# A message-passing kernel whose block loop makes four blocks a turn in place of two

## The chip, the cores and the metric

The kernel runs on one core of a Trainium2 chip. The metric is the device time of one execution in microseconds (us). A core has five engines, each with its own instruction stream: TensorE (PE in the profile; its weight loads are PEld), VectorE (DVE), ScalarE (ACT), GpSimd (POOL) and SyncE (SP), which here only issues DMAs. They meet at semaphores: `wait_ge` holds an engine's stream until a count is reached, `then_inc` raises one.

## The reference

A weighted graph layer on 3,125 nodes with 256 features and 50,000 edges sorted by `dst`, then five layers of mean aggregation with a residual, each part followed by a layer norm:

```python
def reference(x, src, dst, edge_weight, L0_gnn_W, L0_gnn_b, L1_gnn_W):
    h = segment_sum(edge_weight[:, None] * x[dst], src, 3125)   # layer 0 sums over dst, into src
    x = _layernorm(x + h @ L0_gnn_W.T + L0_gnn_b)
    deg = maximum(segment_sum(ones, dst, 3125), 1)
    out = x
    for _ in range(5):
        agg = segment_sum(out[src], dst, 3125) / deg[:, None]
        out = relu((0.1 * x + 0.9 * agg) @ L1_gnn_W)
    return _layernorm(x + out)
```

The graph is the same in all layers, so the kernel builds it once as a dense matrix and multiplies with that.

## The kernel before, in words

Three stages follow each other. The first, to about 65 us, loads the edges, sorts out which edges belong to which window, and multiplies x with the first weight (`turn_item`, `multiply_item`). The second, the edge stage, builds the matrix and does layer 0. The third runs the five layers as matmuls against the matrix (L1034) and the norms.

The change is in the edge stage. The 3,125 nodes, as `dst` of the edges, are cut into NB = 25 blocks of 128, a block into WPB = 8 windows of 16 nodes. A window's edges come in chunks of 128, two chunks to a step; every window has a first step, and a register loop (`all_steps`, L285) runs the further ones, a number that is known only at run time. For one step GpSimd subtracts the window's number from the chunk's values (`scal`, L439); VectorE makes one-hot rows of it (`lo_rows` L732, `key_rows` L734, and at L738 the low part of the weights for one chunk); ScalarE scales the rows by the weight (L528, L531); TensorE multiplies rows with keys into two PSUM tiles, counts and weights (L938, L941, L944). When a window is done ScalarE copies both out (`wadj` L541, `adj` L544) and VectorE writes the remainder of the weights (`weights_lo`, L720).

Layer 0 is interleaved. SyncE turns a block's `wadj` with transposing DMAs, eight pieces to a block, and waits for TensorE between them. In each window TensorE also multiplies one piece of the block before or the one before that (`multiply_piece`, L961), and VectorE adds the result to h (`add_piece`, L747). Two windows are in flight: TensorE's product of a window needs the PSUM side that the window two before it has left, and the row tiles of the two sides alternate.

Every engine walks the blocks in its own copy of the same loop. Blocks 0 and 1 are written out. Then `Fori(1, NB // 2)` runs 11 turns, each with the code of two blocks, even and odd, because `wadj` and some offsets alternate; block 24, which is short, is written out behind it. The loops are L562 on ScalarE, L767 on VectorE, L978 on TensorE; GpSimd has a loop over single blocks (L451) and SyncE's code is all written out. A block begins with `load_block` (L276), which reads the block's step bounds into registers. An engine comes from the last window of block 3, 5, ..., 21 to the first of the next by a jump back, which is ten times, and from block 2, 4, ..., 22 to the next without one. `wadj_place_free` (L555) keeps ScalarE from writing a `wadj` slot that is still being turned, and `adj_spilled` (L567) keeps it from the place where the first two blocks' counts were parked until they are saved.

In the built program, with the load and the multiply of a matmul counted as two and jumps to the next instruction left out, the body of this loop has 426 instructions on VectorE, 289 on ScalarE and 877 on TensorE. Behind the loop TensorE has 9,167.

Of the kernel before, what the change touches and what calls it, by code (L numbers as in the profile page):

```python
# [4 lines left out]
def gnn_resnorm_kernel(  # L5
# [28 lines left out]
    NB = -(-N // P)  # L34
# [3 lines left out]
    WPB = P // WIN  # L38
# [47 lines left out]
    AWAY = 19  # L86
# [3 lines left out]

    PIECES = [range(0, 4)] + [range(i, i + 3) for i in range(4, NB, 3)]
    SLOTS = 4
    assert PIECES[-1][-1] == NB - 1 and len(PIECES) == WPB == 2 * SLOTS
    at[0] = (adj_end + 31) // 32 * 32
    z_start = at[0]
# [112 lines left out]
    def sem(name):  # L208
        return nc.alloc_semaphore(name)
# [27 lines left out]
    adj_spilled, adj_back = sem("adj_spilled"), sem("adj_back")  # L237
# [69 lines left out]
    with nc.Block() as block:  # L307
# [197 lines left out]
        def _(act):  # L505
# [42 lines left out]
            def block_windows(d, place_, slot, n):  # L548
                windows = load_block(act, regs, d)
                for k in range(n):  # L550
                    pair, side = d * (WPB // 2) + k // 2, k % 2
                    copy_window(place_, slot, k, pair, side, windows[k][0])
                    weight_rows(pair + side, 1 - side, windows[k])
# [3 lines left out]
                act.wait_ge(wadj_free, count(wadj_free, d - 1))  # L557

            weight_rows(0, 0, load_first(act, regs))
            for d in range(2):  # L560
                block_windows(d, AWAY + d, d, WPB)
            with act.Fori(1, NB // 2) as two:  # L562
                for s in range(2):
                    d = two * 2 + s
                    wadj_place_free(d)
                    if s == 1:
                        act.wait_ge(adj_spilled, 16)  # L567
                    block_windows(d, d, s, WPB)
            wadj_place_free(NB - 1)
            block_windows(NB - 1, NB - 1, 0, NWU - (NB - 1) * WPB)  # L570

# [45 lines left out]
        def _(dve):  # L617
# [133 lines left out]
            def block_windows(d, slot, n, before):  # L751
                windows = load_block(dve, regs, d)
                for k in range(n):
                    pair, side = d * (WPB // 2) + k // 2, k % 2
                    onehot_steps(pair + side, 1 - side, windows[k])
                    weights_lo(d * WPB + k, slot, k * WIN, side)


                    if k >= 3 and before >= 1:
                        add_piece(d - 1, k - 3)  # L760
                    elif k < 3 and before >= 2:
                        add_piece(d - 2, k + 5)

            onehot_steps(0, 0, load_first(dve, regs))
            for d in range(2):
                block_windows(d, d, WPB, d)
            with dve.Fori(1, NB // 2) as two:  # L767
                for s in range(2):
                    block_windows(two * 2 + s, s, WPB, 2)
            n = NWU - (NB - 1) * WPB  # L770
            block_windows(NB - 1, 0, n, 2)
            for p in range(n - 3, WPB):
# [111 lines left out]
        def _(pe):  # L884
# [80 lines left out]
            def block_windows(d, n, before):  # L965
                windows = load_block(pe, regs, d)
                for k in range(n):
                    w = d * WPB + k
                    window_products(w + 1, d * (WPB // 2) + k // 2 + k % 2, 1 - k % 2, windows[k])
                    if k >= 2 and before >= 1:  # L970
                        multiply_piece(d - 1, k - 2)
                    elif k < 2 and before >= 2:
                        multiply_piece(d - 2, k + 6)

            window_products(0, 0, 0, load_first(pe, regs))
            for d in range(2):
                block_windows(d, WPB, d)
            with pe.Fori(1, NB // 2) as two:  # L978
                for s in range(2):
                    block_windows(two * 2 + s, WPB, 2)  # L980
            n = NWU - (NB - 1) * WPB
            block_windows(NB - 1, n, 2)
            for p in range(n - 2, WPB):
# [87 lines left out]
```

## Time and profile before

| | us |
|---|---|
| median of three runs | 1574.21 (1573.01 to 1575.94) |
| the profiled execution | 1575.55 |
| its span, first to last instruction | 1573.4 |
| TensorE matmuls busy | 1420.3 |
| VectorE busy | 963.2 |
| ScalarE busy | 592.7 |
| GpSimd busy | 170.1 |

The mean clock granted to TensorE over the span is 0.974 of full speed. In a row of the timeline the first number is the start in us from the span's beginning, the second the time taken, and the bracket at the end the time that the engine was idle before it and what it waited for; "issue" means that the profile shows nothing it waited for. A row of the waits has the engine and line that waited, what ended the wait, then the total in us, how often, and the longest. A row of windows has the stretch and its length, then busy us and the number of instructions of PE, PEld, DVE, ACT and POOL, then the granted clock, the mean busy share of the 16 DMA engines, and GB/s. A row of the DMA queues has the number of pieces, MB, and the share of the 16 engines' time; the kind "instruction" carries code.

### The profile page before, as it was taken

How to read it: one execution, taken by the hardware profiler on the slowest of the kernel's cores; microseconds unless marked ns; L12 is line 12 of the kernel's file. 1: busy time of each engine (PE TensorE's matmuls, PEld its weight loads, DVE VectorE, ACT ScalarE, POOL GpSimd, SP SyncE). 2: the span in 40 equal slices, each digit the busy share in tenths (PEclk: the TensorE clock that was granted, in tenths of full speed). 3: DMA queues.
4: the chain of work that ended last, by engine and by line, in shares of the span. 5: the costliest groups of instructions: out<-in, count | busy, mean ns of one | idle time of the engine just before them, and what ended most of it. 6: DMA issues, size and time to landing. Idle time of an engine off the chain costs nothing.

```text
span 1573.4 us, 32047 instructions
## 1 busy us (share of the span) xinstructions
PE 1420.3 (90%) x8398; PEld 798.8 (51%) x8399; DVE 963.2 (61%) x2947; ACT 592.7 (38%) x1667; POOL 170.1 (11%) x703
## 2 busy tenths in 40 slices
PE   3777999999999989988479999999999999999996
PEld 2422455555555555555344555555555555555553
DVE  6566899999999998988747675122222222223434
ACT  1567777777677766665131101111111111110000
POOL 2422222222211111111000000000000000000000
PEclk9999999999999999999579999999999999999998
DMA  3001232333333333435431000111110111121012
GB/s 107 1 0 23 76 62 55 59 60 64 68 67 74 75 72 71 78 72 93 129 117 36 24 23 20 36 35 36 36 36 18 36 36 36 36 111 42 20 36 99
DMA packets 195455, 85.59 MB, mean 54 GB/s; under 512 B 168175, under 2 KB 194019, under 8 KB 194950
## 3 DMA queue, kind: packets, MB, share of 16 engines
q1 hardware_dynamic: 195334, 84.25, 22.5%
q8 instruction: 43, 0.70, 0.2%
q14 instruction: 78, 0.64, 0.1%
HBM read 31.85 MB, written 11.40 MB: 27 GB/s over the span
## 4 chain that ended last, share of the span: by engine, by line
PE 68%; DVE 14%; issue 9%; ACT 5%; DVEq 1%; DMA 1%; ACTq 1%; POOLq 0%; POOL 0%; SPq 0%
PE ps L1034 41%; PE ps L941 5%; PE ps L1008 5%; PE ps L938 5%; PE ps L944 5%; PE ps L961 5%; DVE h L747 4%; DVE lo_rows L732 2%; DVE key_rows L734 2%; ACT lo_rows L528 2%; ACT wadj L541 1%; DVE lo_rows L738 1%; PE ps L474 1%; ACT adj L544 1%; DVE wadj L720 1%
## 5 line engine op out<-in xcount | busy, mean ns | idle before, releaser
L1034 PE MATMUL ps<-adj,xs 128*128 128x448 f16 x3500 | 677.8, 354 | 13.4 <-DVE xs L804 13.4
L1034 PEld LDWEIGHTS ps<-adj,xs 128*128 128x128 f16 x3500 | 343.9, 98 | 326.3 <-issue 18.1
L961 PE MATMUL ps<-y,wadjT 128*128 (+2 forms) x1875 | 246.4, 280 | 12.1 <-DMA wadjT<-wadj 3.3
L938 PE MATMUL ps<-key_rows,lo_rows 128*128 128x400 f16 x658 | 221.6, 337 | 36.7 <-DVE key_rows L734 30.3
L528 ACT ACTIVATE lo_rows<-lo_rows,scal 128x128 f16<-128x128 f16 x658 | 232.7, 398 | 43.0 <-DVE lo_rows L732 42.8
L941 PE MATMUL ps<-key_rows,lo_rows 128*128 128x400 f16 x658 | 222.6, 338 | 19.9 <-ACT lo_rows L528 11.0
L855 DVE TENSOR_TENSOR mean<-ps,inv 128x448 f32<-128x448 f32 x70 | 43.7, 624 | 310.2 <-PE ps L1034 306.4
L607 ACT ACTIVATE hT<-x0T 128x448 f16<-128x448 f32 x70 | 40.4, 577 | 488.3 <-DVE x0T L857 488.3
L944 PE MATMUL ps<-key_rows,lo_rows 128*128 128x400 f16 x658 | 221.4, 336 | 1.0
L961 PEld LDWEIGHTS ps<-y,wadjT 128*128 128x128 f16 (+1 forms) x1875 | 178.9, 100 | 82.8 <-issue 26.6
L747 DVE TENSOR_TENSOR h<-ps,h 128x512 f32<-128x512 f32 (+1 forms) x325 | 204.4, 658 | 10.5 <-PE ps L961 10.4
L734 DVE TENSOR_SCALAR key_rows<-iota_key,scal 128x400 f16<-128x400 f16 x658 | 207.3, 315 | 0.0
L732 DVE TENSOR_SCALAR lo_rows<-iota_lo,scal 128x128 f16<-128x128 f16 x658 | 162.1, 246 | 66.9 <-issue 26.0
L439 POOL TENSOR_TENSOR scal<-tab,win_key 128x4 f32 (+1 forms) x658 | 146.3, 225 | 521.4 <-ACT lo_rows L528 314.0
L541 ACT ACTIVATE wadj<-ps 128x400 f16<-128x400 f32 x196 | 98.6, 503 | 154.1 <-PE ps L944 154.1
L531 ACT ACTIVATE lo_rows<-lo_rows,scal 128x128 f16<-128x128 f16 x329 | 129.3, 393 | 0.0
L938 PEld LDWEIGHTS ps<-key_rows,lo_rows 128*128 128x128 f16 x658 | 64.3, 98 | 114.9 <-issue 47.3
L720 DVE TENSOR_TENSOR wadj<-ps,wadj 128x400 f16<-128x400 f32 x196 | 111.1, 567 | 9.9 <-ACT wadj L541 8.3
L941 PEld LDWEIGHTS ps<-key_rows,lo_rows 128*128 128x128 f16 x658 | 64.3, 98 | 96.7 <-ACT lo_rows L528 65.8
L869 DVE SCALAR_TENSOR_TENSOR xs<-ps,xs 128x256 f16<-128x256 f32 x100 | 42.4, 424 | 110.8 <-ACT xs L611 110.8
L544 ACT ACTIVATE adj<-ps 128x400 f32 (+1 forms) x196 | 97.7, 498 | 0.0
L1008 PE MATMUL ps<-w1s,hT 128*128 128x256 f16 x750 | 88.9, 275 | 3.9 <-DVE hT L863 3.8
(119 smaller groups left out, 689.2 us busy)
## 6 DMA issues: line engine op xcount, KB each, us to landing
x0T<-x0T_scratch SPq DMA_DIRECT2D x35, 448.0 KB, 3.9
inv<-inv_scratch SPq DMA_DIRECT2D x28, 224.0 KB, 3.9
wadjT<-wadj SPq DMA_TRANSPOSE x200, 2.7
x_scratch<-h SPq DMA_DIRECT2D x5, 640.0 KB, 2.9
x0T_scratch<-x0T_ring SPq DMA_DIRECT2D x25, 128.0 KB, 2.1
h<-x_scratch SPq DMA_DIRECT2D x1, 3200.0 KB, 10.3
h<-in_x SPq DMA_DIRECT2D x1, 3072.0 KB
adj_scratch<-adj SPq DMA_DIRECT2D x1, 1600.0 KB, 5.7
```

The lines of the kernel that those rows point to most:

```text
L439: nc.gpsimd.tensor_tensor(out=scal[:, s, q, :], in0=tab[:, chunk + q, :], in1=win_key[:, w, :], op=ALU.subtract).then_inc(scal_ready[s][q], 1)
L528: nc.scalar.activation(rows[:, q, 1, :], rows[:, q, 0, :], ACT.Copy, scale=scal[:, s, q, 2:3]).then_inc(wh_made[s][q], 1)
L531: nc.scalar.activation(rows[:, q, 2, :], rows[:, q, 0, :], ACT.Copy, scale=scal[:, s, q, 3:4]).then_inc(wl_made[s][q], 1)
L732: nc.vector.tensor_scalar(rows[:, q, 0, :], iota_lo[:], scal[:, s, q, 1:2], None, ALU.is_equal).then_inc(lo_made[s][q], 1)
L734: nc.vector.tensor_scalar(key_rows[s][:, q], iota_key[:], scal[:, s, q, 0:1], None, ALU.is_equal).then_inc(key_made[s][q], 1)
L747: nc.vector.tensor_tensor(out=h[:, 2 * q:2 * q + n, :], in0=ps[:, L0B + q % 4, 0:n * D].rearrange("p (b c) -> p b c", c=D), in1=h[:, 2 * q ...
L938: nc.tensor.matmul(ps[:, CNT + side, 0:NB * WIN], lo_rows[s][:, q, 0, :], keys, start=first, stop=True, skip_group_check=True)
L941: nc.tensor.matmul(ps[:, WGT + side, 0:NB * WIN], lo_rows[s][:, q, 1, :], keys, start=first, stop=True, skip_group_check=True)
L944: nc.tensor.matmul(ps[:, WGT + side, 0:NB * WIN], lo_rows[s][:, q, 2, :], keys, start=False, stop=True, skip_group_check=True).then_inc(ro ...
L961: last = nc.tensor.matmul(to, wadjT[p % SLOTS][0:rows, b - PIECES[p][0], a, :], y[0:rows, d * 2 + c, :], start=(n == 0), stop=(n == 2))
L1008: last = nc.tensor.matmul(ps[:, ZL + b % NZL, 0:D], hT[:, k, a, at_:at_ + P], w1s[:, k, c, :], start=(n == 0), stop=(n == 3 * KC - 1))
L1034: last = nc.tensor.matmul(ps[:, AGG + n % 2 * 2 + k, 0:GW], xs[:, layer % 2, b, c, k * P:(k + 1) * P], adj[:, g * GH:(g + 1) * GH, b, :], ...
```

## The change

On each of the three engines the loop takes `TURN` = 4 blocks a turn instead of two, and blocks 0 to 3 are written out ahead of it. The loop then has five turns, for blocks 4 to 23, and the jumps back are those after blocks 7, 11, 15 and 19. No operation on data is added or taken away. GpSimd and SyncE are as before. ScalarE's wait for `adj_spilled`, which stood in every odd block of the loop, stands once ahead of it.

```diff
--- before.py
+++ after.py
@@ -90,6 +90,9 @@
 
     PIECES = [range(0, 4)] + [range(i, i + 3) for i in range(4, NB, 3)]
     SLOTS = 4
+
+    TURN = 4
+    assert (NB - 1) % TURN == 0 and TURN % 2 == 0
     assert PIECES[-1][-1] == NB - 1 and len(PIECES) == WPB == 2 * SLOTS
     at[0] = (adj_end + 31) // 32 * 32
     z_start = at[0]
@@ -557,15 +560,16 @@
                 act.wait_ge(wadj_free, count(wadj_free, d - 1))
 
             weight_rows(0, 0, load_first(act, regs))
-            for d in range(2):
-                block_windows(d, AWAY + d, d, WPB)
-            with act.Fori(1, NB // 2) as two:
-                for s in range(2):
-                    d = two * 2 + s
+            for d in range(TURN):
+                if d >= 2:
                     wadj_place_free(d)
-                    if s == 1:
-                        act.wait_ge(adj_spilled, 16)
-                    block_windows(d, d, s, WPB)
+                block_windows(d, AWAY + d if d < 2 else d, d % 2, WPB)
+            act.wait_ge(adj_spilled, 16)
+            with act.Fori(1, NB // TURN) as turn:
+                for s in range(TURN):
+                    d = turn * TURN + s
+                    wadj_place_free(d)
+                    block_windows(d, d, s % 2, WPB)
             wadj_place_free(NB - 1)
             block_windows(NB - 1, NB - 1, 0, NWU - (NB - 1) * WPB)
 
@@ -762,11 +766,11 @@
                         add_piece(d - 2, k + 5)
 
             onehot_steps(0, 0, load_first(dve, regs))
-            for d in range(2):
-                block_windows(d, d, WPB, d)
-            with dve.Fori(1, NB // 2) as two:
-                for s in range(2):
-                    block_windows(two * 2 + s, s, WPB, 2)
+            for d in range(TURN):
+                block_windows(d, d % 2, WPB, min(d, 2))
+            with dve.Fori(1, NB // TURN) as turn:
+                for s in range(TURN):
+                    block_windows(turn * TURN + s, s % 2, WPB, 2)
             n = NWU - (NB - 1) * WPB
             block_windows(NB - 1, 0, n, 2)
             for p in range(n - 3, WPB):
@@ -973,11 +977,11 @@
                         multiply_piece(d - 2, k + 6)
 
             window_products(0, 0, 0, load_first(pe, regs))
-            for d in range(2):
-                block_windows(d, WPB, d)
-            with pe.Fori(1, NB // 2) as two:
-                for s in range(2):
-                    block_windows(two * 2 + s, WPB, 2)
+            for d in range(TURN):
+                block_windows(d, WPB, min(d, 2))
+            with pe.Fori(1, NB // TURN) as turn:
+                for s in range(TURN):
+                    block_windows(turn * TURN + s, WPB, 2)
             n = NWU - (NB - 1) * WPB
             block_windows(NB - 1, n, 2)
             for p in range(n - 2, WPB):
```

In the built program the bodies now have 850 instructions on VectorE, 574 on ScalarE and 1,749 on TensorE. VectorE at the end of block 3 before: the last add, then the jump back.

```order
L720 TENSOR_TENSOR wadj1_54<-ps,wadj1_54 128x25x16
L746 REGISTER_ALU
L747 TENSOR_TENSOR h_52<-ps,h_52 128x512
L746 REGISTER_ALU
L747 TENSOR_TENSOR h_52<-ps,h_52 128x512
L767 REGISTER_ALU
L767 COMPARE_AND_BRANCH
```

The same place after the change; all lines are three or four further down, and the unconditional branch leads to the very next instruction, the loop's head.

```order
L724 TENSOR_TENSOR wadj1_54<-ps,wadj1_54 128x25x16
L751 TENSOR_TENSOR h_52<-ps,h_52 128x512 x2
L771 UNCONDITIONAL_BRANCH
L771 ISA
L283 TENSOR_LOAD bounds_57
L270 ISA
```

The conditional branch of L767 is gone from here; inside the new body, between its second and third block, the adds are followed by the next block's bounds in the same way:

```order
L724 TENSOR_TENSOR wadj1_54<-ps,wadj1_54 128x25x16
L750 REGISTER_ALU
L751 TENSOR_TENSOR h_52<-ps,h_52 128x512
L750 REGISTER_ALU
L751 TENSOR_TENSOR h_52<-ps,h_52 128x512
L280 ISA
L283 TENSOR_LOAD bounds_57
```

TensorE at the end of its loop body before, where the products of an old block (`y`, `wadjT`) are followed by the jump:

```order
L958 REGISTER_ALU
L961 MATMUL ps<-y_50,wadjT1_63 128x256 x6
L958 REGISTER_ALU
L961 MATMUL ps<-y_50,wadjT1_63 128x256 x3
L978 REGISTER_ALU
L978 COMPARE_AND_BRANCH
```

And after, between the first and the second pair of blocks in the new body, where no jump stands any more:

```order
L962 REGISTER_ALU
L965 MATMUL ps<-y_50,wadjT1_63 128x256 x6
L962 REGISTER_ALU
L965 MATMUL ps<-y_50,wadjT1_63 128x256 x3
L280 ISA
L283 TENSOR_LOAD bounds_57
```

Only the jump has gone; the operations around it stand in the same order.

## Rows read from the trace of the kernel before

**Rows 1.** Windows, 240 to 280 us: busy us (instructions), clock, DMA share, GB/s

```profile
240.00:280.00 40.00, 37.55 (x238) 21.28 (x237) 36.88 (x141) 29.55 (x90) 10.97 (x46) 1.00 0.31 59
```

**Rows 2.** Waits of the whole span: us in total, times, longest us

```profile
DVE lo_rows L732 <- issue: 26.0, 12, 2.9
```

**Rows 3.** Timeline, VectorE at two block ends: start us, us, operation, idle before

```profile
216.03 0.55 DVE L720 TENSOR_TENSOR wadj<-ps,wadj 128x400 f16<-128x400 f32 x1
...
217.71 0.23 DVE L732 TENSOR_SCALAR lo_rows<-iota_lo,scal 128x128 f16<-128x128 f16 x1
...
219.62 0.56 DVE L720 TENSOR_TENSOR wadj<-ps,wadj 128x400 f16<-128x400 f32 x1
...
243.80 0.56 DVE L720 TENSOR_TENSOR wadj<-ps,wadj 128x400 f16<-128x400 f32 x1
244.28 1.28 DVE L747 TENSOR_TENSOR h<-ps,h 128x512 f32<-128x512 f32 x2
248.15 0.25 DVE L732 TENSOR_SCALAR lo_rows<-iota_lo,scal 128x128 f16<-128x128 f16 x1 [2.58 <-issue]
```

**Rows 4.** Timeline, VectorE after five later jumps back

```profile
305.29 0.25 DVE L732 TENSOR_SCALAR lo_rows<-iota_lo,scal 128x128 f16<-128x128 f16 x1 [2.50 <-issue]
...
411.25 0.25 DVE L732 TENSOR_SCALAR lo_rows<-iota_lo,scal 128x128 f16<-128x128 f16 x1 [2.52 <-issue]
...
506.21 0.25 DVE L732 TENSOR_SCALAR lo_rows<-iota_lo,scal 128x128 f16<-128x128 f16 x1 [2.60 <-issue]
...
597.06 0.25 DVE L732 TENSOR_SCALAR lo_rows<-iota_lo,scal 128x128 f16<-128x128 f16 x1 [2.78 <-issue]
...
685.40 0.25 DVE L732 TENSOR_SCALAR lo_rows<-iota_lo,scal 128x128 f16<-128x128 f16 x1 [2.88 <-issue]
```

**Rows 5.** Windows, blocks 3, 4, 9, 10, 12, 13, 17 and 18

```profile
219.62:250.06 30.44, 28.39 (x178) 15.89 (x177) 27.17 (x102) 22.69 (x69) 8.08 (x32) 1.00 0.32 62
250.06:276.76 26.70, 25.69 (x166) 14.90 (x165) 26.70 (x103) 19.70 (x61) 7.96 (x32) 1.00 0.29 55
386.27:413.17 26.90, 23.93 (x153) 13.45 (x152) 23.27 (x83) 18.89 (x56) 5.51 (x26) 1.00 0.38 69
413.17:436.50 23.33, 21.75 (x144) 12.77 (x144) 22.98 (x82) 16.99 (x51) 5.06 (x25) 1.00 0.33 63
461.48:482.81 21.33, 19.95 (x132) 11.83 (x132) 21.08 (x72) 15.14 (x45) 4.08 (x18) 1.00 0.32 62
482.81:507.17 24.36, 21.54 (x141) 12.19 (x138) 21.28 (x73) 16.79 (x49) 4.50 (x22) 1.00 0.45 83
575.25:598.97 23.72, 20.07 (x132) 11.60 (x130) 20.40 (x67) 15.96 (x46) 4.33 (x20) 0.99 0.48 85
598.97:620.38 21.41, 20.42 (x128) 11.78 (x127) 20.21 (x67) 14.33 (x42) 3.46 (x19) 0.94 0.35 68
```

**Rows 6.** Waits of VectorE from 192 to 361 us

```profile
DVE lo_rows L732 <- PE ps L944: 2.7, 7, 1.2
```

**Rows 7.** Timeline, TensorE and ScalarE at the first jump back

```profile
247.33 0.38 PE L961 MATMUL ps<-y,wadjT 128*128 x2
248.69 0.34 PE L938 MATMUL ps<-key_rows,lo_rows 128*128 128x400 f16 x1 [0.97 <-DVE key_rows L734]
...
246.77 0.50 ACT L541 ACTIVATE wadj<-ps 128x400 f16<-128x400 f32 x1 [0.90 <-PE ps L944]
...
248.43 0.40 ACT L528 ACTIVATE lo_rows<-lo_rows,scal 128x128 f16<-128x128 f16 x1 [0.77 <-DVE lo_rows L732]
```

**Rows 8.** Windows, four us after the jump back at 597

```profile
598.00:602.00 4.00, 3.98 (x16) 1.95 (x16) 3.09 (x13) 1.79 (x7) 0.60 (x2) 0.57 0.08 16
```

**Rows 9.** DMA queues from 188 to 249 us: packets, MB, share of 16 engines

```profile
q8 instruction: 4, 0.07, 0.5%
```

**Rows 10.** DMA queues from 249 to 727 us

```profile
q14 instruction: 50, 0.41, 0.3%
```

**Rows 11.** DMA queues from 727 us on

```profile
q8 instruction: 35, 0.57, 0.3%
```

## The prediction

> **What bounds the kernel now.** I read the waits first, then the timeline of VectorE around its longest idle times, then windows cut at the blocks, and last the DMA queues. The edge stage (blocks 0 to 24, about 65 to 760 us) is shared by TensorE and VectorE: from 240 to 280 us they are busy 37.55 and 36.88 of 40 us [rows 1]. VectorE's idle time there is almost all of one kind: `lo_rows` at L732 waits for nothing that the profile shows, 12 times, 26.0 us in all, 2.9 at most [rows 2]. Ten of those twelve stand at the same place in the program. Inside a turn, between blocks 2 and 3, VectorE goes from the last window's add straight on: L732 follows at 217.71 with no idle, and from one `wadj` at L720 to the next 3.59 us pass (216.03 to 219.62). At the end of the turn, with the same work, L720 and the adds at 243.80 and 244.28 are followed by 2.58 us of nothing before L732 at 248.15 [rows 3]. So the jump back to the head of the loop costs VectorE some 2.5 us, and the loop of 11 turns jumps back ten times: 2.58 at 248 us, then 2.50, 2.52, 2.60, 2.78 and 2.88 at 305, 411, 506, 597 and 685 us [rows 3, 4], and four more at 360, 461, 552 and 642, for which, with the two small ones, 26.0 - 15.9 = 10.1 us are left.
>
> The DMA queues that carry instructions say why. From 249 to 727 us queue q14 moves 50 pieces, 0.41 MB, which is 8 KB each and five in a turn [rows 10]; q8 moves four of 16 KB while the loop's first turn runs [rows 9], and has no row at all from 249 to 727. After the loop, where TensorE alone runs long straight code (9,167 instructions of the built program), q8 has 35 pieces, 0.57 MB [rows 11]: 262 instructions to a piece, so about 64 bytes each, and q8 is TensorE's. VectorE's body, 426 instructions or about 27 KB, is thus loaded anew in every turn; TensorE's, 877 with a load and a multiply counted for each matmul, is loaded once and stays. Within the turn the next piece comes in time, at the jump back it does not.
>
> **What the change removes.** Blocks 2 and 3 become straight code and the loop has five turns of four blocks, so four jumps back (after blocks 7, 11, 15 and 19) in place of ten. Six go, after blocks 3, 5, 9, 13, 17 and 21. Their idle times on VectorE sum to 2.58 + 2.50 + 2.52 + 2.60 + 2.78 + 2.88 = 15.86 us [rows 3, 4]. The four kept are some 2.5 us each today (10.1 / 4), and I leave them so: VectorE's body grows to 850 instructions, and what did not stay at 426 does not stay at 850.
>
> **What is late next.** Not all of it comes off the end, because TensorE uses the pause to catch up. At 248 us it is idle for only 0.97 us, not 2.58 [rows 7]: it still had products of the old block. The price is read from blocks with equal work, before and after a jump (windows run from the first L720 of a block to that of the next). Block 3 takes 30.44, less its stall of 2.58 is 27.86; block 4, which starts with TensorE caught up, takes 26.70 [rows 5]. The difference, 1.16 us, is TensorE's slower pace, and VectorE's waits for L944 (2.7 us, 7 times, from 192 to 361 us) are part of it [rows 6]. With the jump gone block 4 runs like block 3. So of the first two removals 1.16 each is given back (for the one after block 5 I take the same). After block 9: 26.90 - 2.52 - 23.33 = 1.05. After block 13, compared with block 12: 24.36 - 2.60 - 21.33 = 0.43. [...] Given back: 1.16 + 1.16 + 1.05 + 0.43 - 0.47 - 0.47 = 2.86 us.
>
> **What it adds.** Straight code for two more blocks is loaded once, in order, as blocks 0 to 3 are now; block 2's loads left VectorE no idle at 217.71 [rows 3]: nothing. ScalarE's wait for the spilled counts moves to before the loop and is met long before in both: nothing. ScalarE's body doubles from 289 to 574 instructions, more than the 426 that do not stay on VectorE, so I expect it to begin to stall at its four jumps back. Its first copy after the jump starts at 246.77, 1.4 us before VectorE's first operation at 248.15, and it has 0.90 us of waiting for TensorE ahead of that copy and 0.77 for VectorE behind it [rows 3, 7]. A stall like VectorE's, begun at the same place, ends under VectorE's own: nothing, at most 0.5 us each, 2 in all. Its edge has that cover only as long as VectorE stalls too. GpSimd and SyncE keep their code.
>
> TensorE's body doubles to 1,749 instructions, and no row shows whether that stays. What the rows give is the two ends: it stays, cost 0; or it goes, and the four jumps back cost what VectorE's do, 2.6 us, counted from TensorE's last product at 247.33 [rows 7]: first product at about 249.9 in place of 248.69, 1.2 us late, and the catching up of 1.2 us lost as well, so up to 2.4 us each, 5 to 10 in all. I take 0: the nearest row is q8's silence from 249 us on, and none shows TensorE's code being dropped.
>
> [...]
>
> **Sum.** 15.86 - 2.86 = 13.0 us. The profiled execution took 1575.55 us (its span 1573.4, the rest outside); 1575.55 - 13.0 = 1562.55. It lies 1.34 above the median of the three runs, 1574.21, and against that the forecast is 1561.2 us.
>
> **Rivals.** (a) *TensorE gives nothing back:* its pace is only a matter of waiting for ScalarE and VectorE, all 15.9 us come off, and the spells at the lower clock after 597 and 685 us go too (0.57 over 4 us is 1.7 us of work lost, for two edges up to 3.4, of which I count half): 1574.2 - 17.6 = 1556.6. For it: in blocks 13 and 17 the give-back is 0.43 and less than nothing. Against: 1.16 in blocks 3 and 4, which have the most steps. (b) *TensorE's code no longer stays:* 13.0 less 5 to 10, 1566 to 1571. For it: the body doubles and nothing in the trace bounds its room. Against: a full turn passed after the first load without one piece. (c) *Slower:* TensorE's body does not fit, every piece of it is loaded in each turn, and each load stops the engine, not just the one at the jump. 1,749 instructions are 7 pieces, 28 loads in the four later turns; at 1 us each 28 us, and 1574.2 - 13 + 28 = 1589. It decides from 13 / 28 = 0.46 us a load. Against: VectorE loads five pieces a turn and only one shows; q8's first four [rows 9] left no idle. (d) *No change:* the stall is a matter of the loop as a whole, and a turn of twice the length waits about twice as long. Five to 5.5 us at four edges give 20 to 22 in place of 26: 1570 to 1574 after the 2 or so that are given back. Against: pieces are of one size.
>
> **How the numbers follow.** Forecast 0.60 (its own range 1558.5 to 1565), (a) 0.14, (b) 0.16, (c) 0.04, (d) 0.06. The range goes from (a)'s 1556.5 to 1570.5 in (b) and leaves out about 0.12. A measurement of this kernel can tell 0.2%, 3.1 us: faster is below 1571.1. That is the forecast, (a), nearly all of (b) and a little of (d): 0.90. Same: the rest of (b) and (d), 0.06. Slower: 0.04.
>
> **What would show it.** Four idle times of L732 over 2 us in place of ten, none after blocks 3, 5, 9, 13, 17 and 21; block 4 at about 27.8 us and block 10 at about 24.4; `wadj` copies of ScalarE behind the four jumps later by a few tenths only; no q8 piece between the end of the first turn and the loop's exit. Wrong if q8 shows pieces at every jump (b, c), if the four idle times left grow to 5 us (d), or if blocks 4 and 6 stay at 26.7 (a).

## The result: 0.56% faster, five us short of the forecast

The kernel with four blocks a turn takes 1566.41 us (median of five runs, 1565.68 to 1569.72). Against the kernel before, 1574.21 us (also a median of five) on the same chip, that is a ratio of 0.9944, 95% interval 0.9933 to 0.9956: 6.9 to 10.5 us faster. The forecast was 1561.2, its own range 1558.5 to 1565. The time lies outside that range and among the numbers of rival (b), 1566 to 1571, whose mechanism the code queues below rule out.

The waits of VectorE in the kernel after, from 192 to 721 us (engine, line, what ended the wait: us in total, times, longest); L724, L736 and L948 are L720, L732 and L944 of before:

```profile
DVE wadj L724 <- ACT wadj L544: 11.0, 28, 1.5
DVE lo_rows L736 <- issue: 10.0, 4, 2.8
DVE lo_rows L736 <- PE ps L948: 5.4, 12, 1.2
```

The same view of the kernel before, from 192 to 727 us, a stretch that the rows above don't show:

```profile
DVE lo_rows L732 <- issue: 25.5, 10, 2.9
DVE wadj L720 <- ACT wadj L541: 8.1, 18, 1.2
DVE lo_rows L732 <- PE ps L944: 2.7, 7, 1.2
```

Ten pauses became four and 15.5 us of them went. But the waits for ScalarE's copy rose by 2.9 us and those for TensorE's last product by 2.7. These 5.6 us are most of what was given back, 6.6 us (worked out below); I had counted 2.9.

The end of block 3, where [rows 3] had the first pause, and the four pauses that are left:

```profile
246.81 1.28 DVE L751 TENSOR_TENSOR h<-ps,h 128x512 f32<-128x512 f32 x2
248.00 0.24 DVE L736 TENSOR_SCALAR lo_rows<-iota_lo,scal 128x128 f16<-128x128 f16 x1
...
252.56 0.25 DVE L736 TENSOR_SCALAR lo_rows<-iota_lo,scal 128x128 f16<-128x128 f16 x1 [0.49 <-PE ps L948]
...
362.19 0.26 DVE L736 TENSOR_SCALAR lo_rows<-iota_lo,scal 128x128 f16<-128x128 f16 x1 [2.38 <-issue]
...
460.08 0.25 DVE L736 TENSOR_SCALAR lo_rows<-iota_lo,scal 128x128 f16<-128x128 f16 x1 [2.04 <-issue]
...
550.51 0.25 DVE L736 TENSOR_SCALAR lo_rows<-iota_lo,scal 128x128 f16<-128x128 f16 x1 [2.83 <-issue]
...
637.87 0.25 DVE L736 TENSOR_SCALAR lo_rows<-iota_lo,scal 128x128 f16<-128x128 f16 x1 [2.73 <-issue]
```

Windows of blocks 3, 4, 9, 10, 17 and 18, which answer to [rows 5]:

```profile
221.75:249.92 28.17, 26.74 (x172) 15.30 (x171) 27.13 (x103) 20.95 (x65) 8.12 (x32) 1.00 0.32 61
249.92:278.19 28.27, 26.97 (x174) 15.36 (x172) 27.11 (x103) 21.10 (x65) 7.88 (x32) 1.00 0.35 60
388.01:412.28 24.27, 22.92 (x149) 13.16 (x149) 23.22 (x82) 18.04 (x54) 5.25 (x25) 1.00 0.35 68
412.28:436.14 23.86, 22.64 (x149) 12.98 (x147) 23.09 (x82) 17.59 (x53) 5.27 (x25) 1.00 0.36 70
...
574.12:595.09 20.97, 19.26 (x131) 11.37 (x129) 20.37 (x68) 15.08 (x44) 3.97 (x19) 1.00 0.44 86
595.09:616.05 20.96, 19.48 (x130) 11.42 (x129) 20.23 (x67) 14.94 (x44) 3.73 (x18) 1.00 0.40 79
```

Block 3 lost its pause, 30.44 to 28.17; block 4 went from 26.70 to 28.27. Cut like this, the whole stage reads as below: us from the first weights' remainder (L720) of a block to that of the next, summed, for the kernel before, the kernel after, and the experiments of the next section that this concerns. Each column is one traced execution.

| blocks | before | after | VectorE alone | TensorE alone | after, TensorE shifted | VectorE written out | that, rows first |
|---|---|---|---|---|---|---|---|
| 3 to 6 | 114.28 | 113.32 | 112.17 | 115.10 | 112.59 | 112.18 | 107.10 |
| 7, 8 | 52.37 | 52.94 | 52.76 | 52.81 | 53.08 | 51.29 | 52.91 |
| 9, 10 | 50.23 | 48.13 | 48.45 | 51.23 | 48.22 | 48.75 | 52.68 |
| 11, 12 | 46.31 | 46.83 | 46.40 | 46.37 | 52.40 | 44.84 | 52.07 |
| 13, 14 | 46.46 | 44.89 | 45.05 | 47.50 | 45.69 | 44.92 | 52.27 |
| 15, 16 | 45.98 | 46.25 | 45.92 | 46.00 | 49.89 | 43.12 | 51.83 |
| 17, 18 | 45.13 | 41.94 | 42.23 | 45.39 | 42.50 | 42.09 | 51.72 |
| 19, 20 | 43.39 | 43.65 | 44.24 | 43.03 | 50.75 | 41.25 | 51.60 |
| 21, 22 | 43.89 | 40.75 | 41.08 | 43.97 | 42.35 | 40.98 | 51.69 |
| 2, 23 | 46.34 | 46.39 | 46.39 | 46.37 | 48.25 | 46.30 | 52.58 |
| 2 to 23 | 534.39 | 525.09 | 524.70 | 537.76 | 545.73 | 515.73 | 576.44 |

In this stretch the kernel after gains 9.30 us, where the sum had 13.0. The profiled execution, 1569.72 us, is the longest of the five and shows only 5.8 us of it. Block 2 begins 2.13 us later than before, behind a spell at the lower clock that the kernel before does not have there (nor have VectorE alone, TensorE alone and all three written out, while ScalarE alone and VectorE written out have it, at means of 0.57 and 0.60, so it goes with no one engine's change); and what follows block 23 is 1.70 us longer. Windows of the kernel after:

```profile
67.00:71.00 4.00, 3.59 (x12) 1.63 (x12) 2.08 (x12) 2.05 (x7) 0.40 (x2) 0.57 0.00 0
```

and of the kernel before:

```profile
67.00:71.00 4.00, 3.58 (x18) 1.31 (x16) 2.41 (x13) 2.48 (x9) 0.79 (x4) 1.00 0.00 0
```

The code queues of the kernel after, from 249 to 727 us, answer to [rows 10]:

```profile
q14 instruction: 75, 0.61, 0.4%
q8 instruction: 8, 0.13, 0.1%
```

Seven of q8's eight pieces lie in the loop's first turn and one behind the exit; from 358 to 720 us it has no row. q14 went from 50 pieces to 75, as ScalarE now loads too: from 192 to 721 us it pauses at its four jumps.

```profile
ACT wadj L544 <- issue: 10.5, 4, 3.0
```

### The profile page after: what moved, and what is told of

It is laid out like the page before. It is cut to its first block, busy times and chain, and to the rows that moved or that the text cites. A ratio compares the mean times of both kernels' runs of the same rounds, so it can differ in the third digit from the quotient of the medians.

```text
span 1568.0 us, 31862 instructions
## 1 busy us (share of the span) xinstructions
PE 1419.0 (91%) x8398; PEld 798.7 (51%) x8399; DVE 964.4 (62%) x2947; ACT 590.9 (38%) x1667; POOL 170.0 (11%) x703
## 4 chain that ended last, share of the span: by engine, by line
PE 70%; DVE 11%; issue 8%; ACT 6%; DMA 2%; ACTq 1%; DVEq 1%; POOLq 0%; POOL 0%; SPq 0%
PE ps L1038 42%; PE ps L945 6%; PE ps L1012 5%; PE ps L948 5%; PE ps L942 5%; PE ps L965 5%; DVE h L751 3%; ACT lo_rows L531 2%; ACT wadj L544 2%; ACT adj L547 1%; DVE lo_rows L736 1%; DMA wadjT<-wadj 1%; DVE key_rows L738 1%; PE ps L477 1%; DVE lo_rows L742 1%
## 5 line engine op out<-in xcount | busy, mean ns | idle before, releaser
L965 PE MATMUL ps<-y,wadjT 128*128 (+2 forms) x1875 | 245.3, 279 | 13.6 <-DMA wadjT<-wadj 3.9
L945 PE MATMUL ps<-key_rows,lo_rows 128*128 128x400 f16 x658 | 222.0, 337 | 22.8 <-ACT lo_rows L531 12.4
L948 PE MATMUL ps<-key_rows,lo_rows 128*128 128x400 f16 x658 | 220.4, 335 | 1.1 <-DVE lo_rows L742 0.2
L965 PEld LDWEIGHTS ps<-y,wadjT 128*128 128x128 f16 (+1 forms) x1875 | 178.2, 100 | 83.2 <-issue 25.3
L736 DVE TENSOR_SCALAR lo_rows<-iota_lo,scal 128x128 f16<-128x128 f16 x658 | 162.9, 248 | 55.6 <-PE ps L948 26.9
L724 DVE TENSOR_TENSOR wadj<-ps,wadj 128x400 f16<-128x400 f32 x196 | 111.3, 568 | 12.4 <-ACT wadj L544 11.2
L945 PEld LDWEIGHTS ps<-key_rows,lo_rows 128*128 128x128 f16 x658 | 64.2, 98 | 101.3 <-ACT lo_rows L531 71.5
```

The costliest lines, as they stand in the source:

```text
L736: nc.vector.tensor_scalar(rows[:, q, 0, :], iota_lo[:], scal[:, s, q, 1:2], None, ALU.is_equal).then_inc(lo_made[s][q], 1)
L945: nc.tensor.matmul(ps[:, WGT + side, 0:NB * WIN], lo_rows[s][:, q, 1, :], keys, start=first, stop=True, skip_group_check=True)
L948: nc.tensor.matmul(ps[:, WGT + side, 0:NB * WIN], lo_rows[s][:, q, 2, :], keys, start=False, stop=True, skip_group_check=True).then_inc(ro ...
L965: last = nc.tensor.matmul(to, wadjT[p % SLOTS][0:rows, b - PIECES[p][0], a, :], y[0:rows, d * 2 + c, :], start=(n == 0), stop=(n == 2))
```

## The experiments

### One engine at a time

VectorE alone with four blocks a turn; the others as before (and correspondingly for the next two).

```diff
-            for d in range(2):
-                block_windows(d, d, WPB, d)
-            with dve.Fori(1, NB // 2) as two:
+            for d in range(TURN):
+                block_windows(d, d % 2, WPB, min(d, 2))
+            with dve.Fori(1, NB // TURN) as turn:
...
```

> VectorE alone takes four blocks a turn; ScalarE and TensorE keep two. Theory (the gain is VectorE's six pauses of 2.5 to 2.9 us, less what TensorE's pace gives back): 7 to 9 us faster than before, as with the full change, VectorE with four idle times over 2 us, ScalarE without a pause of its own. Rival 1 (ScalarE's longer body costs the full change something): 9 to 12 us faster here, better than the full change by more than 1 us. Rival 2 (all three must change together, since the others' jumps hold VectorE up once its own are gone): under 4 us faster.

1565.47 us, ratio 0.9936 (0.9919 to 0.9952): 9.7 us faster than its 1575.17. That is the whole gain. From 192 to 719 us VectorE has four pauses (10.0 us), ScalarE none. Rival 2 falls. Rival 1 does not: 9.7 us is its number and not the theory's 7 to 9, and by the ratios this run is 1.3 us better than the full change, though the intervals overlap. The stage takes 524.70 us against 525.09 with all three engines changed, but that hides two things of opposite sign. Blocks 3 to 6 take 112.17 against 113.32, and the 1.15 us come from blocks 3 and 5 (27.73 and 28.12 against 28.17 and 28.60); blocks 19 and 20 take 0.59 us more here, where the clock falls at 636.7 us and not in the kernel after. Over the four blocks before a jump, where ScalarE's pauses would show, the full change is 0.2 us longer. So what the other two bodies cost is about 1 us, in blocks 3 and 5, and not by ScalarE's pauses.

ScalarE alone:

> ScalarE alone takes four blocks a turn; VectorE and TensorE keep two. Theory: within 1 us of before; ScalarE's code (queue q14) is now loaded in every turn, and its four stalls lie beside VectorE's own. Rival 1 (ScalarE's new stalls cost what is missing from my sum): 2 to 4 us slower than before.

1577.86 us, ratio 1.0015 (1.0005 to 1.0025). ScalarE now pauses four times at its jumps, 10.5 us in all, longest 2.8, yet the stage takes 534.92 against 534.39: hidden beside VectorE's own pauses, as the theory said. The whole is 2.4 us slower by the ratio, more than the theory's 1 us and within the rival's 2 to 4, but the trace does not put that on the pauses. Block 2 begins 1.5 us late, behind the same spell at the lower clock as in the kernel after. The stage itself has both signs: 1.16 us more in blocks 9 and 10, 1.07 more in 13 and 14, 2.24 less in 15 to 18. The clock follows the same pattern: it falls in blocks 10 and 14, where before has it high, and not in blocks 16 and 18, where before has it low. Windows of this kernel:

```profile
415.00:419.00 4.00, 3.93 (x18) 2.22 (x17) 3.26 (x11) 2.09 (x7) 0.70 (x4) 0.57 0.00 0
511.00:515.00 4.00, 4.00 (x19) 2.33 (x18) 4.00 (x15) 2.64 (x8) 0.79 (x4) 0.59 0.01 2
```

TensorE alone:

> TensorE alone takes four blocks a turn; VectorE and ScalarE keep two. Theory: within 1 us of before, q8 without a piece between the end of the first turn and the loop's exit. Rival (TensorE's jumps or its code loading carry some of the loss or gain): over 2 us from before in either direction.

1580.66 us, ratio 1.0032 (1.0020 to 1.0043): 5.5 us slower, the rival's side. TensorE's code does stay (from 361 to 730 us q8 has no row), so it is not lost code. The trace has 3.4 us in the stage and 1.3 behind it. 1.3 us are blocks 3, 5 and 7, 0.4 to 0.5 longer each while q8 brings the new body; another 2.0 are blocks 10 and 14, which begin at the lower clock:

```profile
414.00:418.00 4.00, 4.00 (x20) 2.06 (x18) 3.05 (x11) 1.88 (x6) 0.78 (x4) 0.62 0.00 0
509.00:513.00 4.00, 3.98 (x17) 2.31 (x18) 4.00 (x17) 2.64 (x9) 0.56 (x3) 0.57 0.11 17
```

The kernel before in the same two stretches:

```profile
414.00:418.00 4.00, 3.76 (x28) 2.33 (x26) 4.00 (x16) 2.89 (x9) 0.54 (x3) 1.00 0.30 51
509.00:513.00 4.00, 3.94 (x28) 2.34 (x25) 4.00 (x16) 3.09 (x11) 0.84 (x4) 1.00 0.26 51
```

TensorE had the same work to do in either kernel, and in both it had waited out VectorE's pause just ahead of these stretches (idle for 1.85 and 1.92 us before, 1.82 and 1.95 here); the clock fell to 0.50 after that wait in one and stayed at 1.00 in the other. This is one trace of each, but the mean clock of the eleven runs here (0.970 to 0.973) is lower than of most of the 22 runs of before (0.971 to 0.976). It is part of why the parts do not add up: by the ratios, times 1575, they are -10.1, +2.4 and +5.0 us, together -2.7, and all three at once are -8.8. In the kernel after those two pauses are gone, and the clock does not fall there. In the stage it falls four times in the kernel before, five times here, and once in the kernel after. Why blocks 3, 5 and 7 are longer here, the runs don't show: the kernel after has nearly the same in blocks 3 and 5, but with its loop moved by 64 instructions (below) block 5 takes 28.15 us in place of 28.60.

### No jump at all

Blocks 0 to 23 written out on all three engines:

> Blocks 0 to 23 are written out on all three engines, no jump left. Theory (jumps cost VectorE 2.5 us each, of which TensorE's pace lets some 6 in 10 off the end): before's 26.0 us of pauses go, less about 40%, so 13 to 17 us faster than before, 5 to 8 faster than four blocks a turn; no idle time of VectorE over 1.5 us with no cause shown. If TensorE gave back nothing: 24 to 26 us faster. Rival (long straight code has a price of its own, each new piece of code of TensorE stopping it for some tenths of a us): less than 10 us faster than before.

1557.07 us, ratio 0.9884 (0.9864 to 0.9904), 18.1 us faster, a little more than the theory's 17. Of 26 us of pauses about 30% come back, not 40%. q8 brings 32 pieces from 249 to 709 us and the stage takes 515.05 us, against 515.73 in the next run, where TensorE loads nothing there; so straight code that is loaded once costs next to nothing over the whole stage.

The same on VectorE alone, the others with two blocks a turn:

```diff
-            with dve.Fori(1, NB // 2) as two:
-                for s in range(2):
-                    block_windows(two * 2 + s, s, WPB, 2)
+            for d in range(NB - 1):
+                block_windows(d, d % 2, WPB, min(d, 2))
```

> VectorE's blocks 0 to 23 written out, ScalarE and TensorE with two blocks a turn as before, so that neither of them loads code anew. Theory (only VectorE's jumps cost anything): as fast as with all three written out or up to 2 us faster, 16 to 20 us faster than before. Rival (the jumps of ScalarE and TensorE hold VectorE up once its own are gone): 2 us or more slower than with all three written out.

1556.09 us, ratio 0.9870 (0.9849 to 0.9891), the fastest of all: 19.3 us faster than before, where four blocks a turn bring 7.8 by the medians. ScalarE's and TensorE's jumps, with two blocks a turn, cost nothing that shows (515.73 us for the stage with them, 515.05 without), and TensorE loads none there (q8 has no row from 249 to 710 us).

### Is it TensorE's work that gives the pauses back?

The third product of `multiply_piece`, the low part of y, is left out of the kernel before and of the kernel after.

```diff
-                    for n, (a, c) in enumerate(((0, 0), (0, 1), (1, 0))):
+                    for n, (a, c) in enumerate(((0, 0), (0, 1))):
```

> The kernel before with the third product of multiply_piece (the low part of y) left out, so that TensorE has about 0.3 us less to do in each window; two blocks a turn. Theory (TensorE's pace is what gives back): blocks 4 and 6 stay near 26.7 us or fall a little, since VectorE set them; blocks 3 and 5 stay near 30.4; VectorE's waits for L944 vanish. The numbers are the base for its pair.

> The kernel after with the same third product left out; pair of the lightened kernel before. Theory (TensorE's pace is the second bound): with it lighter the pauses come off nearly whole; blocks 3 to 6 take together at least 4 us less than in the lightened kernel before (5.1 us of pauses went), against 1 us for the unlightened pair, and the pair's medians stand 12 to 16 us apart. Rival (what is given back is not TensorE's pace but ScalarE's new pauses or VectorE's own code loading): blocks 3 to 6 gain 1 to 2.5 us and the pair stands 7 to 10 us apart.

1567.95 and 1559.30 us: 8.7 apart, the rival's number, where the theory wanted 12 to 16. Blocks 3 to 6 gain 2.5 us (114.65 to 112.12) where it wanted 4, and VectorE's waits for L944 did not vanish (3.2 us against 2.7 from 192 to 361 us). Block 4 of either, before first:

```profile
252.33:278.99 26.66, 23.29 (x141) 12.37 (x140) 26.66 (x102) 19.58 (x60) 8.13 (x32) 1.00 0.30 55
```

```profile
247.14:275.38 28.24, 24.55 (x146) 12.86 (x146) 27.15 (x102) 21.08 (x65) 7.81 (x32) 1.00 0.33 60
```

TensorE has 2.4 us less to do in the block than in the kernel after (24.55 against 26.97), and the block takes 28.24 against 28.27. My theory fell here: in these blocks TensorE's amount of work is not the bound. (Later it has a share: the lightened kernel before takes 527.88 us for the stage where before takes 534.39.) Nor are ScalarE's pauses, as block 4 has none. The timeline of one window of the lightened kernel after shows what is, ScalarE first, then TensorE:

```profile
260.83 0.50 ACT L544 ACTIVATE wadj<-ps 128x400 f16<-128x400 f32 x1 [1.06 <-PE ps L948]
261.23 0.50 ACT L547 ACTIVATE adj<-ps 128x400 f32 x1
261.61 0.69 ACT L531 ACTIVATE lo_rows<-lo_rows,scal 128x128 f16<-128x128 f16 x2
...
264.27 0.50 ACT L544 ACTIVATE wadj<-ps 128x400 f16<-128x400 f32 x1 [0.81 <-PE ps L948]
```

```profile
262.07 0.34 PE L945 MATMUL ps<-key_rows,lo_rows 128*128 128x400 f16 x1 [0.45 <-ACT lo_rows L531]
...
263.90 0.33 PE L948 MATMUL ps<-key_rows,lo_rows 128*128 128x400 f16 x1
264.07 0.60 PE L965 MATMUL ps<-y,wadjT 128*128 x4
```

It is a circle. ScalarE waits for the window's last product (L948) before it copies (260.83); the next window's rows stand behind its two copies (261.61); TensorE waits for those rows (262.07) and needs 1.83 us to its last product (263.90); then ScalarE copies again (264.27). 3.44 us go round for one window, 28.2 for eight are 3.53 each. The products that I had left out (L965) lie beside the circle, while ScalarE copies. VectorE's own work is 26.7 us a block, 3.34 a window, so the circle is the slower. Its two waits stand in all eight windows of the block (247.14 to 275.38 us):

```profile
ACT wadj L544 <- PE ps L948: 7.2, 8, 1.1
PE ps L945 <- ACT lo_rows L531: 3.1, 8, 0.5
```

### Opening the circle

ScalarE scales the next window's rows ahead of the copies:

```diff
-                    copy_window(place_, slot, k, pair, side, windows[k][0])
                     weight_rows(pair + side, 1 - side, windows[k])
+                    copy_window(place_, slot, k, pair, side, windows[k][0])
```

> The kernel before with ScalarE scaling the rows of the next window ahead of copying out the last one. New theory (what gives the pauses back is not TensorE's amount of work, which the lightened pair has shown, but a circle: ScalarE's copies wait for TensorE's last product of a window, its scaled rows stand behind the copies, and TensorE's next products wait for those rows; 3.5 us a window in blocks 3 to 6, where VectorE's own work is 3.3): the circle is broken, block 4 stays at 26.7 us, blocks 3 and 5 come to about 29.3 (26.7 and the pause) in place of 30.4, and the whole is 3 to 8 us faster than before. Rival (the copies, now late, hold TensorE's window after next, whose PSUM they free): as fast as before or up to 10 us slower, with TensorE waiting for the copies.

> The kernel after with the same swap on ScalarE; pair of the one above. New theory: with the circle broken the pauses come off nearly whole, blocks 3 to 6 take about 26.7 to 27.3 us each and together at least 4 us less than in the swapped kernel before; medians of the pair 12 to 17 us apart, against 9 for the unswapped pair. Rival (VectorE itself, its code loading or the DMA traffic set 28.2 us): blocks 3 to 6 stay at 28.2 and the pair stands 7 to 10 us apart.

> VectorE's blocks 0 to 23 written out, ScalarE and TensorE with two blocks a turn, and the swap on ScalarE. New theory: no pause and no circle, every block at VectorE's own pace; 24 to 32 us faster than before and the fastest of all. Rival as for the pair: no faster than the same without the swap, which was 19.3 us faster than before.

1712.38, 1699.54 and 1686.89 us, ratios 1.0877, 1.0788 and 1.0710: far outside all expectations. Blocks 3 and 4 of the swapped kernel before and of the swapped kernel after:

```profile
229.50:265.74 36.24, 28.06 (x169) 15.55 (x168) 27.46 (x101) 22.59 (x65) 6.58 (x33) 0.95 0.24 47
265.74:299.12 33.38, 29.27 (x176) 16.85 (x175) 27.37 (x101) 22.59 (x65) 6.57 (x33) 0.95 0.25 50
```

```profile
230.72:264.10 33.38, 27.60 (x173) 15.46 (x172) 27.37 (x101) 22.59 (x65) 6.58 (x33) 1.00 0.31 45
264.10:297.49 33.39, 27.96 (x173) 15.46 (x172) 27.38 (x102) 22.60 (x65) 6.58 (x33) 1.00 0.32 56
```

The swap put VectorE into a new circle. ScalarE waits for VectorE's last rows of the next window, copies only then, and VectorE waits for the copy; waits of the swapped kernel before:

```profile
DVE wadj L720 <- ACT wadj L541: 147.3, 196, 0.8
```

Not TensorE but VectorE waited for the late copies, so neither theory nor rival had it. Yet the pair tells something. With VectorE in the circle a pause goes through whole and nothing is given back: block 3 loses 2.86 us, block 4 stays at 33.38, and the stage goes from 667.25 to 650.93, 16.3 us for the six pauses, which were 15.9 us long. The medians stand 12.8 us apart, because block 2 begins 1.2 us later in the second kernel and what follows block 23 is 3.3 us longer; that number lies in the theory's 12 to 17, but at another pace than it had in mind. In these kernels, whether a removed pause counts depends on whether its engine is in the circle that sets the pace.

The last run moves only the first step's rows ahead of the copies, on top of the fastest kernel:

```diff
+                    weight_rows(pair + side, 1 - side, windows[k], further=False)
                     copy_window(place_, slot, k, pair, side, windows[k][0])
-                    weight_rows(pair + side, 1 - side, windows[k])
+                    weight_rows(pair + side, 1 - side, windows[k], first=False)
```

> VectorE's blocks 0 to 23 written out, the others two blocks a turn, and on ScalarE the rows of the next window's first step scaled ahead of the copies, those of its further steps behind them as before. Theory (a circle of ScalarE's copies, its scaled rows and TensorE's products sets 3.5 us a window in blocks 3 to 6): this opens the circle without putting VectorE into a new one, since the first step's rows are ready while ScalarE waits for TensorE's last product; blocks 3 to 6 take 26.7 us each in place of 28.1, and the whole is 4 to 10 us faster than the same without it (1556.1 us). Rival (ScalarE is not in the circle; the pace is TensorE's or that of the transfers): blocks 3 to 6 stay at 28.1 and the time within 2 us of 1556.1. Rival 2 (the copies come late as in the full swap): slower than 1556.1 by 5 us or more, VectorE waiting for the copies.

1614.77 us, ratio 1.0252 (1.0238 to 1.0266). Two of its blocks, 4 and 16:

```profile
242.59:269.40 26.81, 25.79 (x175) 16.27 (x176) 26.77 (x102) 21.89 (x65) 7.97 (x32) 1.00 0.35 62
558.90:584.76 25.86, 21.15 (x136) 12.18 (x135) 20.60 (x67) 16.58 (x47) 3.86 (x20) 1.00 0.32 63
```

Block 4 of the same kernel without this order:

```profile
248.83:277.04 28.21, 26.90 (x173) 15.39 (x172) 27.14 (x102) 21.10 (x65) 7.64 (x32) 1.00 0.30 59
```

Blocks 3 to 6 take 26.68, 26.81, 26.90 and 26.70 us in place of 28.1 (27.7 to 28.2), with no pause anywhere in either: VectorE's own pace, as the circle theory said, and nothing changed but ScalarE's order. That settles what set 28.2 in blocks 3 to 6. What sets the pace of the later blocks was not tested apart. But the forecast for the whole missed by over 60 us: from block 8 on, where most windows have fewer steps, every block takes about 26 us in place of 20 to 25, because ScalarE then waits for VectorE's rows and VectorE for the copy. Waits of this kernel over the whole span:

```profile
DVE wadj L729 <- ACT wadj L549: 77.4, 103, 0.8
```

```profile
ACT lo_rows L531 <- DVE lo_rows L741: 219.6, 235, 1.8
```

Rival 2 had the price, in other blocks. A version that takes this order in blocks 3 to 6 alone was not tried.

### TensorE's room for code

64 small semaphore increments on TensorE ahead of the blocks of the kernel after move its loop by 64 instructions:

```diff
             regs = window_registers(pe, "pe_window")
+            for _ in range(64):
+                pe.sem_inc(pad_sem, 1)
```

> The kernel after with 64 small semaphore increments on TensorE ahead of its blocks, which move its loop by 64 instructions and nothing else. Theory (TensorE's room for code is bounded by pieces of 256 instructions at fixed places; the unmoved body of 1,749 fills it to the last piece): the moved body touches one piece more, q8 then brings pieces in each of the four later turns, and the time is 2 to 10 us above that of the kernel after, with a pause of TensorE after blocks 7, 11, 15 and 19. Rival (the room is larger, 1,749 instructions stay wherever they lie): no q8 piece from the end of the first turn to the exit, and within 1 us of the kernel after.

1600.26 us, ratio 1.0155 (1.0133 to 1.0178): 33 us slower than the kernel after by the two ratios, beyond the theory's 10. The traced execution is the fastest of its four, and 26.4 us longer in span than that of the kernel after. The queue of TensorE's code from 372 to 750 us, and the timeline at the jump after block 11:

```profile
q8 instruction: 28, 0.46, 0.5%
```

```profile
466.78 0.93 PE L968 MATMUL ps<-y,wadjT 128*128 x7
...
472.19 0.25 DVE L743 TENSOR_SCALAR lo_rows<-lo_rows,scal 128x128 f16<-128x128 f16 x1
...
473.49 0.51 PE L945 MATMUL ps<-key_rows,lo_rows 128*128 128x400 f16 x1 [5.79 <-issue]
```

The same body, 64 instructions further on, no longer stays, but not at once. Its first turn (blocks 4 to 7) brings seven pieces, as in the kernel after. The second (blocks 8 to 11) brings none: q8 has no row from 356 to 467 us, TensorE does not pause after block 7, and the blocks take as long as in the kernel after. The three turns behind the jumps after blocks 11, 15 and 19 bring nine pieces each, and TensorE pauses there for 5.79, 5.38 and 6.25 us; the 28th piece comes at the exit. Other waits of TensorE with no cause shown are small: those at this line (L945) are 18.8 us in the stage, of which the three are 17.4. VectorE starts its last operation at 472.19 and then waits for TensorE. The stage takes 20.6 us more than in the kernel after, mostly in blocks 11, 12, 15, 16, 19 and 20. The clock has its part in that: its mean over the stage is 0.97, against 1.00 in the kernel after. Another 8.9 us are lost ahead of block 2, before the moved loop begins, and go to the increments: TensorE's first product comes after 11.51 us of idle time, where the kernel after has 1.87, and the clock is low.

```profile
75.59 0.49 PE L945 MATMUL ps<-key_rows,lo_rows 128*128 128x400 f16 x1 [11.51 <-issue]
```

```profile
67.00:82.00 15.00, 6.33 (x20) 2.44 (x20) 2.04 (x10) 2.15 (x6) 0.80 (x4) 0.54 0.00 0
```

A body of 1,749 instructions stays at one place and not at the other, so the length alone does not decide. The theory's pieces of 256 instructions at fixed places, and a room that the unmoved body fills to the last piece, were my guess, and this run does not show them: it shows 28 pieces of some 16 KB (0.46 MB), and a second turn that found everything in place. The runs show only the two places.

## Why the prediction was right, and where its size was off

- *The jump back costs VectorE 2.5 us, and six go* [rows 3, 4]: right. No pause is left at the six places, and changing VectorE alone brings the whole gain.
- *The four kept stay at some 2.5 us*: right, 10.0 us in all, where the same four were 9.65 before. Rival (d), a pause that grows with the turn, is out.
- *"With the jump gone block 4 runs like block 3", 1.16 us given back for each*: the step whose size was off, and whose cause was wrong. Given back in all were 15.86 - 9.30 = 6.6 us, not 2.86. By places: 4.1 in blocks 3 to 6 (I had 2.32), 0.4 in 9 and 10 (1.05), 1.0 in 13 and 14 (0.43), -0.4 in 17 and 18 (-0.47), -0.3 in 21 and 22 (-0.47), and 1.7 in blocks where I had looked for nothing. Block 3 of before, less its pause, 27.86 us, was no steady pace: with VectorE's pauses gone and nothing else changed, block 3 takes 27.73 and the three after it 28.1 to 28.2, so block 3 still used slack from block 2, and a pause of before bought time for two blocks. That is 3.0 of the 4.1 us in blocks 3 to 6; and it was not "TensorE's slower pace" but the circle of ScalarE's order and TensorE's products, which the lightened pair and the run with the split order show for these blocks. What sets the give-back in the later blocks is not shown.
- *Straight code for two more blocks: nothing*: too low. The other 1.1 us of those 4.1 are missing when VectorE alone is changed, and TensorE alone has 0.4 and 0.5 us more in blocks 3 and 5. The cause is open.
- *The two terms of -0.47 in the sum*: for the removal after block 17 it is 23.72 - 2.78 - 21.41 [rows 4, 5], and -0.4 came of it. For the one after block 21 no run shows the term, and -0.3 was measured there. In the kernel before the clock is low behind the pause at 597 us (0.57 over four us [rows 8], 0.50 at its lowest) and in the kernel after it is not (1.00 over blocks 17 and 18); in the stage it falls four times before and once after.
- *ScalarE begins to stall at its four jumps, hidden*: right, 10.5 us of pauses for 0.2 us in the four blocks where they lie. But the sign that I named was too fine: its first copy after a jump led VectorE's first operation by 1.4 us at the first jump of before; now it leads by 0.38, 0.00, 0.69 and 0.29 us, later by 0.7 to 1.4.
- *TensorE's 1,749 instructions stay, cost 0*: right, no q8 piece from the end of the first turn to the exit. But by luck of the place: 64 instructions further on the body does not stay, and the stage takes 20.6 us more, which would have turned the gain into a loss. The way is that of rival (b), a pause at the jump, but of 5.4 to 6.3 us where it had 2.6. Rival (c) had a price of the right order by another way, each load stopping the engine; that its 28 loads are also the number counted is chance, as it had four turns of seven and the run three of nine and one at the exit. "None shows TensorE's code being dropped" was no ground for 4%, when no row bounded the room.
- *Block 4 at 27.8, block 10 at 24.4*: 28.27 and 23.86.
- Rival (a), nothing given back, was wrong for the stage as a whole; only for the removals after blocks 17 and 21 was nothing given back, as it said.
- The measured time is among rival (b)'s numbers, but not by its way: no piece of TensorE's code is loaded in a later turn.

The forecast's miss is 5.2 us against the median. 3.7 of it is the give-back (6.6 - 2.9, with the 0.3 by which the four kept pauses grew); the rest, 1.5, is less than the runs of either kernel differ among themselves.

## What to carry to other kernels

When a pause goes from an engine, look at which circle of waits sets the pace between pauses: if the engine is in it, the pause comes off whole (the swapped pair, 16.3 us for pauses of 15.9), if not, the circle takes part of the gain back (the kernel here, 9.3 us for 15.9), and an interval that follows a pause can still hold slack that must not be read as the steady pace (block 3 with VectorE alone changed, 27.73 us, against 28.1 to 28.2 for the three after it). Before a loop body is lengthened, ask for each engine apart whether its code is loaded in every turn today: VectorE's was (10 pauses), TensorE's was not, and lengthening TensorE's and ScalarE's bodies brought nothing, while with the loop 64 instructions further on it costs 20.6 us in the stage. Writing out only the engine that pauses was the better change, 19.3 us in place of 7.8.

## What the runs showed of the hardware that I had not expected

- Whether TensorE's code stayed depended on where the loop lies, not only on its length: its body of 1,749 instructions stays at one place, and 64 instructions further on it stays for the second turn and is loaded anew in the three behind it (28 pieces, pauses of 5.4 to 6.3 us, twice VectorE's 2.0 to 2.9 in the kernels before and after).
- VectorE's and ScalarE's pauses at a jump have the same size, 2.0 to 3.0 us, whether their body has 426, 574 or 850 instructions (the kernels before and after, and those with one engine changed; with TensorE's loop moved one of VectorE's is 4.7 us).
- Two spells in which TensorE's granted clock reads 0.50 in place of 1.00 (means of 0.62 and 0.57 over 4 us) come or go at the same pauses, with the same work, between kernels that differ only in their loops (one trace of each); each goes with 1 us more (blocks 10 and 14 with TensorE or ScalarE alone changed).
- A row of 64 semaphore increments held TensorE back for some 10 us: 11.51 us of idle time ahead of its first product of the stage, against 1.87 without them.
